# Attention and mixture-of-experts FFN on one core: expert outputs summed in PSUM instead of one by one on VectorE

**Profile.** How to read it: one execution, slowest core, us unless ns; L and a number is a source line. 1 busy time by engine, 2 the same in 40 slices (tenths; PEclk the granted TensorE clock), 3 DMA queues, 4 the chain that set the end, 5 groups by cost and what they waited for, 6 DMA issues and landing times. The chain is left out here.

```text
span 153.9 us, 4090 instructions
## 1 busy us (share of the span) xinstructions
PE 130.5 (85%) x1379; PEld 95.3 (62%) x1379; DVE 132.2 (86%) x511; ACT 82.2 (53%) x159; POOL 63.4 (41%) x129
## 2 busy tenths in 40 slices
PE   0384593579999998799999999978999999999991
PEld 0263483435775665355687767756777878778770
DVE  4699999679598889999989999999999997796773
ACT  3269198468044116727899805795873244744320
POOL 8319326198988568975923122426200000000000
PEclk9999567559999879999999999999999999999999
DMA  4999366021111002000000000000200020002002
GB/s 145 286 271 229 71 169 159 12 44 33 19 38 42 9 18 51 8 8 0 0 4 6 0 0 4 0 0 0 75 0 0 2 72 0 2 0 72 0 0 68
DMA packets 13284, 7.38 MB, mean 48 GB/s; under 512 B 1696, under 2 KB 12976, under 8 KB 13264
## 3 DMA queue, kind: packets, MB, share of 16 engines
q1 hardware_dynamic: 12816, 6.83, 18.2%
q10 hardware_dynamic: 448, 0.30, 0.6%
HBM read 4.83 MB, written 1.05 MB: 38 GB/s over the span
## 5 line engine op out<-in xcount | busy, mean ns | idle before, releaser
L1500 DVE SCALAR_TENSOR_TENSOR xs<-bank,comb,xs 128x128 f32<-128x128 f32 x128 | 35.9, 342 | 5.5 <-PE bank L1015 5.4
L1015 PEld LDWEIGHTS bank<-w,hh 128*128 128x128 f32 x280 | 35.5, 191 | 6.4 <-issue 1.6
L1015 PE MATMUL bank<-w,hh 128*128 128x128 f32 x280 | 37.3, 278 | 0.6 <-DVE xs L1500 0.4
L996 PE MATMUL bank<-xnT,w 128*128 128x512 f16 x120 | 31.5, 379 | 0.9 <-DVE hh L1481 0.9
L653 ACT ACTIVATE hh<-bank 128x512 f32<-128x512 f32 x36 | 21.0, 594 | 19.6 <-PE bank L996 19.4
L960 PEld LDWEIGHTS bank<-vx,ct 64*64 64x64 f32 x512 | 16.2, 134 | 4.3 <-issue 2.7
L960 PE MATMUL bank<-vx,ct 64*64 64x17 f32 x512 | 17.8, 208 | 0.2 <-DVE ct L1336 0.2
L996 PEld LDWEIGHTS bank<-xnT,w 128*128 128x128 f16 x120 | 11.3, 98 | 8.2 <-issue 1.7
L409 POOL TENSOR_TENSOR kw<-vx,tok 128x128 f32<-128x128 f32 x32 | 12.6, 425 | 5.8 <-DVE tok L1326 3.4
L916 PE MATMUL bank<-qblk,kT 128*64 128x512 f16 x96 | 14.2, 410 | 0.6 <-issue 0.4
L1336 DVE SCALAR_TENSOR_TENSOR ct<-bank,dd 128x512 f32<-128x512 f32 x16 | 10.9, 685 | 2.0 <-PE bank L916 1.6
(11 more groups left out here) (135 smaller groups left out, 232.6 us busy)
## 6 DMA issues: line engine op xcount, KB each, us to landing
xs<-in_x SPq DMA_DIRECT2D x4, 256.0 KB, 5.7
cx<-in_ctx SPq DMA_DIRECT2D x4, 256.0 KB, 6.0
qblk<-qT SPq DMA_DIRECT2D x32, 32.0 KB, 2.0
w<-in_w SPq DMA_DIRECT2D x2, 512.0 KB, 4.5
mr<-in_mr SPq DMA_DIRECT2D x2, 384.0 KB, 7.1
out<-xs SPq DMA_DIRECT2D x3, 256.0 KB, 2.3
gl<-in_gl SPq DMA_DIRECT2D x1, 384.0 KB, 5.3
mr<-pm SPq DMA_DIRECT2D x12, 8.0 KB, 1.9
```

What stands on the lines that cost most here:

```text
L996: ins = pe.matmul(pH[e % 2][:, :], w12[:, u, e], xnT2[:, f % 2, v], start=(i == 0), stop=(i == 2))
L1015: ins = pe.matmul(pO[n % 2][:, t * P:(t + 1) * P], hh[:, e, t * P:(t + 1) * P], w2[:, e], start=True, stop=True)
L1500: ins = V.scalar_tensor_tensor(ob[:, a], src[:, t * P:(t + 1) * P], comb[:, f % 2, t, e:e + 1], (ob if e else x2)[:, a], ALU.mult, ALU.add)
```

**Old kernel.**

- median of 3 runs: 155.47 us (155.13 to 156.13)
- profiled execution: 155.67 us, span 153.9 us
- TensorE matmuls busy: 130.5 us (85%)
- VectorE busy: 132.2 us (86%)
- ScalarE busy: 82.2 us (53%)
- GpSimd busy: 63.4 us (41%)
- 105 to 150 us of the span: TensorE busy: 44.1 of 45 us
- the same stretch: VectorE, ScalarE, GpSimd busy: 39.0, 24.3, 2.5 us
- granted TensorE clock after 95 us: 1.00

**Reference program.**

```python
# x: (8, 256, 128) fp32 = 2048 tokens of width 128
x = x + _L0_xattn_ref(_layernorm(x), ctx, ctx, ...)
x = x + _L0_ffn_ref(_layernorm(x), ...)

# _L0_ffn_ref, E = 8 experts, K = 2, F = D = 128
logits = xf @ router_w
probs = jax.nn.softmax(logits, axis=-1)
topw, topi = jax.lax.top_k(probs, K)
combine = jnp.zeros((n, E)).at[jnp.arange(n)[:, None], topi].add(topw)
h = jax.nn.silu(jnp.einsum('nd,edf->nef', xf, w1))
ye = jnp.einsum('nef,efd->ned', h, w2)
routed = jnp.einsum('ne,ned->nd', combine, ye)
gate, up = split(xf @ shared_gate_up)
shared = jax.nn.silu(gate) * up @ shared_down
return routed + jax.nn.sigmoid(xf @ shared_gate_w) * shared
```

**Patch.** Groups 1 to 3 no longer go through `accumulate`. Group 0 does as before.

- The token's weight is applied to the hidden values: the weights of a group are transposed (`turn_comb`), copied (`comb_copy`), written to a DRAM tensor and read back with each expert's row broadcast over all 128 partitions (`spread`, nine transfers of 256 KB a group). `silu` now works in place in PSUM, and VectorE multiplies it by that row into `hh` (`multiply`); for the shared expert a second product brings in the up half. `hidden(f, e+2)` waits for this product.
- `mixed_down` sums all experts in one PSUM bank, with `w2` stationary and 512 tokens moving. In group 1 it is one fp32 matmul of 512 columns an expert. In groups 2 and 3 `w2` and the weighted hidden values are split into two half-precision parts and three matmuls are made; the high part comes from ScalarE for even experts (`hidden_high`) and from VectorE for odd ones (`odd_high`), the low part from GpSimd (`hidden_low`), which also splits `w2` once (`w2_planes`).
- The sum is copied out of PSUM (`copy_back`), transposed back (`turn_back`), and added to the residual (`add_back`). In group 3 experts 7 and 8 are left in fp32 with tokens on partitions (`late_down`, `last_down`), added in PSUM to the transposed sum of the others.
- Router work of groups 2 and 3 is pulled together: one switch of ScalarE's table to Exp and back serves both. VectorE makes the products 0 and 1 of group 1 ahead of `token_stats(6)` and `accumulate(0, 7)`.

```diff
--- before.py
+++ after.py
...
+LAST = 7
...
-        ex = sb("ex", [P, GRP, NS])
+        ex = sb("ex", [P, 2, GRP, NS])
...
+        qflat = qblk[:, :].rearrange("p k a h s -> p (k a h s)")
+        bc = qflat[:, 0:2 * NS * WIDE].bitcast(f32).rearrange("p (e w) -> p e w", e=NS)
+        hl = qflat[:, 2 * NS * WIDE:(2 * NS + 6) * WIDE].rearrange("p (k u w) -> p k u w", k=3, u=2)
+        yT = qflat[:, (2 * NS + 6) * WIDE:(2 * NS + 8) * WIDE].bitcast(f32)
+        cT = wk[:, :].rearrange("p n s -> p (n s)")[0:NS, 0:WIDE]
+        w22 = w1[:, :].rearrange("p n d -> p (n d)")[:, 0:NS * D].bitcast(f16)\
+            .rearrange("p (u e d) -> p u e d", u=2, e=NS)
+        xnT = (xnT2[:, 0], xnT2[:, 1], xnT2[:, 0],
+               gl[:, 0:2 * WIDE].bitcast(f16).rearrange("p (u w) -> p u w", u=2))
+        combs = nc.dram_tensor("combs", (NF, NS, WIDE), f32, kind="Internal").ap()
...
+            def spread(f):
+                sp.wait_ge(combT_copied, f)
+                sp.dma_start(combs[f], cT).then_inc(combs_out, 16)
+                sp.wait_ge(combs_out, 16 * f)
+                for e in range(NS):
+                    if f == 1:
+                        sp.wait_ge(scores_done, TPB * (B - 3 + e // 4))
+                    else:
+                        sp.wait_ge(mul_ready, NS * (f - 2) + e + 1)
+                    sp.dma_start(bc[:, e], combs[f, e:e + 1].to_broadcast([P, WIDE])).then_inc(bc_in[e], 16)
...
+            spread(1)
             store(0)
+            spread(2)
+            spread(3)
             store(1)
             store(2)
             store(3)
...
+            def w2_planes():
+                pool.wait_ge(ffn_in, 16 * 4)
+                pool.wait_ge(w1_lo, W1P)
+                for i in range(0, NS, 3):
+                    link(G.tensor_copy(w22[:, 0, i:i + 3], w2[:, i:i + 3]))
+                for i in range(0, NS, 3):
+                    ins = G.tensor_tensor(w22[:, 1, i:i + 3], w2[:, i:i + 3], w22[:, 0, i:i + 3], ALU.subtract)
+                ins.then_inc(w2_split, 1)
+
+            def hidden_low(f, e):
+                n = NS * (f - 2) + e
+                if e % 2:
+                    pool.wait_ge(hi_odd, (NS // 2) * (f - 2) + e // 2 + 1)
+                else:
+                    pool.wait_ge(hi_even, (NS - NS // 2) * (f - 2) + e // 2 + 1)
+                G.tensor_tensor(hl[:, n % 3, 1], hh[:, e], hl[:, n % 3, 0], ALU.subtract).then_inc(lo_ready, 1)
...
+            w2_planes()
+            for e in range(NS):
+                hidden_low(2, e)
+            for e in range(LAST):
+                hidden_low(3, e)
...
             def silu(f, e):
                 act.wait_ge(hid_done, NH * f + e + 1)
-                if f >= 1:
-                    act.wait_ge(down_done, NS * (f - 1) + e + 1)
-                A.activation(hh[:, e], pH[e % 2][:, :], ACT.Silu).then_inc(silu_ready, 1)
+                A.activation(pH[e % 2][:, :] if f else hh[:, e], pH[e % 2][:, :], ACT.Silu).then_inc(silu_ready, 1)
+
+            def comb_copy(f):
+                act.wait_ge(combT_done, f)
+                if f >= 2:
+                    act.wait_ge(combs_out, 16 * (f - 1))
+                A.copy(cT, pX[0:NS, :]).then_inc(combT_copied, 1)
+
+            def hidden_high(f, e):
+                n = NS * (f - 2) + e
+                act.wait_ge(mul_ready, NS * (f - 1) + e + 1)
+                if n >= 3:
+                    act.wait_ge(down_done, NS * 2 + n - 2)
+                A.copy(hl[:, n % 3, 0], hh[:, e]).then_inc(hi_even, 1)
+
+            def copy_back(f):
+                act.wait_ge(down_done, NS * f + (NS if f < NF - 1 else LAST))
+                if f >= 2:
+                    act.wait_ge(turned, f - 1)
+                A.copy(yT, pO[f % 2][:, :]).then_inc(yT_ready, 1)
...
+            comb_copy(1)
...
             silu_table()
             silu(1, 0)
             silu(1, 1)
+            normalise_again(6)
             silu(1, 2)
-            normalise_again(6)
+            normalise_again(7)
             silu(1, 3)
+            xn_high(3)
             silu(1, 4)
-            normalise_again(7)
             silu(1, 5)
             exp_table()
             router_exp(2)
+            router_exp(3)
             silu_table()
             silu(1, 6)
+            comb_copy(2)
             silu(1, 7)
             silu(1, 8)
-            xn_high(3)
+            comb_copy(3)
             silu(2, 0)
             silu(2, 1)
+            copy_back(1)
+            hidden_high(2, 0)
             silu(2, 2)
             silu(2, 3)
+            hidden_high(2, 2)
             silu(2, 4)
             silu(2, 5)
+            hidden_high(2, 4)
...
+            hidden_high(3, 6)
             silu(3, 8)
-            act.wait_ge(acc_ready, NF * NS)
+            copy_back(3)
+            act.wait_ge(acc_ready, NS + NF - 1)
             act.dma_start(o_v[:, NT - TPB:NT, :], ob[:, NT - TPB:NT]).then_inc(out_done, 16)
...
                     pe.wait_ge(decay_ready, TPB * (EARLY - 1) + e + 1)
+                elif f == 0:
+                    pe.wait_ge(silu_ready, e - 1)
                 elif e >= 2:
-                    pe.wait_ge(silu_ready, NS * f + e - 1)
+                    pe.wait_ge(mul_ready, NS * (f - 1) + e - 1)
+                elif f == 1 and e == 0:
+                    pe.wait_ge(silu_ready, NS)
+                elif f == 1:
+                    pe.wait_ge(up_ready, 1)
                 elif e == 0:
-                    pe.wait_ge(silu_ready, NS * f)
+                    pe.wait_ge(gated, f - 1)
                 else:
-                    pe.wait_ge(up_ready, f)
+                    pe.wait_ge(mul_ready, NS * (f - 1))
                 for i, (u, v) in enumerate(PAIR):
-                    ins = pe.matmul(pH[e % 2][:, :], w12[:, u, e], xnT2[:, f % 2, v],
+                    ins = pe.matmul(pH[e % 2][:, :], w12[:, u, e], xnT[f][:, v],
                                     start=(i == 0), stop=(i == 2))
                 ins.then_inc(hid_done, 1)
 
             def down(f, e):
                 n = NS * f + e
+                if f:
+                    mixed_down(f, e)
+                    return
                 if e < E:
                     pe.wait_ge(silu_ready, n + 1)
                 else:
-                    pe.wait_ge(up_ready, f + 1)
+                    pe.wait_ge(up_ready, 1)
                 if n >= 2:
                     pe.wait_ge(acc_ready, n - 1)
                 elif n == 0:
...
                     pe.wait_ge(ct_ready, TPB * EARLY)
                 else:
                     pe.wait_ge(tok_ready, 2)
-                if n < NF * NS - 1:
-                    for t in range(GRP):
-                        ins = pe.matmul(pO[n % 2][:, t * P:(t + 1) * P], hh[:, e, t * P:(t + 1) * P], w2[:, e],
-                                        start=True, stop=True)
-                    ins.then_inc(down_done, 1)
+                for t in range(GRP):
+                    ins = pe.matmul(pO[n % 2][:, t * P:(t + 1) * P], hh[:, e, t * P:(t + 1) * P], w2[:, e],
+                                    start=True, stop=True)
+                ins.then_inc(down_done, 1)
+
+            def mixed_down(f, e):
+                out = pO[f % 2]
+                if e == 0:
+                    if f == 1:
+                        pe.wait_ge(acc_ready, E)
+                    elif f == 2:
+                        pe.wait_ge(acc_ready, NS)
+                        pe.wait_ge(w2_split, 1)
+                    else:
+                        pe.wait_ge(yT_ready, f - 2)
+                if f == 1:
+                    pe.wait_ge(mul_ready, e + 1)
+                    ins = pe.matmul(out[:, :], w2[:, e], hh[:, e], start=(e == 0), stop=(e == E))
                 else:
+                    n = NS * (f - 2) + e
+                    end = E if f < NF - 1 else LAST - 1
+                    pe.wait_ge(lo_ready, n + 1)
+                    for i, (u, v) in enumerate(PAIR):
+                        ins = pe.matmul(out[:, :], w22[:, u, e], hl[:, n % 3, v],
+                                        start=(e == 0 and i == 0), stop=(e == end and i == 2))
+                ins.then_inc(down_done, 1)
+
+            def late_down():
+                pe.wait_ge(mul_ready, NS * (NF - 2) + LAST + 1)
+                pe.wait_ge(acc_ready, NS + 2)
+                pe.wait_ge(ti_ready, B)
+                pe.wait_ge(combT_copied, NF - 1)
+                for t in range(GRP):
+                    s = slice(t * P, (t + 1) * P)
+                    pe.matmul(late[t][:, 0:P], hh[:, LAST, s], w2[:, LAST], start=True, stop=False)
+
+            def last_down():
+                pe.wait_ge(yT_ready, NF - 1)
+                pe.wait_ge(mul_ready, NS * (NF - 1))
+                for t in range(GRP):
+                    s = slice(t * P, (t + 1) * P)
+                    pe.matmul(late[t][:, 0:P], yT[:, s], ident, start=False, stop=False)
+                    pe.matmul(late[t][:, 0:P], hh[:, E, s], w2[:, E], start=False, stop=True).then_inc(late_done, 1)
+
```

(237 more changed lines are left out.)

33 lines of the change are left out of this document (17 added, 16 removed).

**Predicted.** TensorE was taken to bound the kernel from about 107 us to the last down product. The terms, -1 + 1.2 + 1 + 1.5, were summed to about 2.5 us slower; forecast 157.6 us, range 153.6 to 161.0.

**Outcome.** The kernel now needs 4.3% more time.

The changed kernel takes 162.34 us (median of 4 runs, 161.5 to 163.34); the kernel before took 155.8 us beside it (155.13 to 156.13). The ratio is 1.0428, 95% interval 1.0354 to 1.0502: slower by about 6.5 us. The profiled execution has a span of 160.2 us, against 153.9 us before.

What follows compares the result with a forecast made beforehand.

Steps and rivals of the forecast that it cites:

- had not been the bound: VectorE, per expert: four accumulations become one product of 0.68 us; no gain counted, as VectorE's accumulations were mostly covered.
- TensorE bounds the kernel: From about 107 us to the last down product; each expert costs 1.54 us of hidden and down matmuls, back to back.
- Saved matmul time: Sixteen half-precision down products save 3.8 us, group 1 about 0.3 us; after added turns and fp32 products, about 1 us less.
- The first down waits 1.4 us more: Start of group 1: the first down waits for an accumulation now behind two products; 1.4 us more, entered as 1.2 us.
- The table switch holds back a product: near 1 us: ScalarE's switch to Exp and back (2 x 1.28 us) delays a product that a hidden product needs: near 1 us.
- The first down product of group 2: Start of group 2: it needs SiLU, product, copy out, high and low part in series; near 1.5 us idle.
- GpSimd's low part: At 128x512, at most twice the 0.67 us of 128x256: 1.3 us an expert, as long as TensorE's 1.3 us.
- The tail: After the last hidden product: stays as it is, by estimate.

**Why the prediction was wrong.**

The prediction was 157.6 us, with a range up to 161.0 us; the kernel took 162.34 us. The direction, slower by over 1%, came true; the size did not.

**The main cause.** The stretch of group 1, from its third hidden product to the first of group 2, grew from 13.1 to 21.4 us. TensorE was idle for 5.0 us of it, against 0.5 us before, and got about 2 us of matmuls that had stood later or are new (a down product, group 3's logits, two turns of weights). The idle time is in the main VectorE's serial order: its products now stand between TensorE's matmuls, and group 3's router work, most of which came in group 2 before the change, has to pass through it in group 1 too. Two runs show it from two sides. With nothing but the low part of group 3's input moved ahead of one accumulation and one choice on VectorE, the stretch shrank by 2.6 us and the median to 160.24 us. With group 3's router work put back behind group 1 the stretch shrank to 16.7 us, though 3.0 us of that came back in group 2, for 160.5 us in all.

**The step that failed: VectorE "had not been the bound", so its queue in group 1 had no term.** The sum named two waits in group 1: an accumulation, 1.2 us, and a product behind the table switch, 1 us. It put the router work of group 3, which the change pulls in there, at nothing. The trace has 2.32 us of idle TensorE before group 3's logits, for a low part whose input had been ready 2.4 us earlier. Even the sum of VectorE's work would have warned: it had been busy for 12.5 of 13.1 us in that stretch, and after the change had 15.7 us of work there, 2.6 us more than the old stretch was long. In all TensorE's idle time there grew by 4.5 us, where the sum had 2.2 us.

**"TensorE bounds the kernel", so its work was counted.** Right for the kernel before (44.1 of 45 us busy; ScalarE was busy for 22.3 us of these, not 24.3). In group 1 of the changed kernel it did not hold: TensorE was busy for 16.5 of 21.4 us there.

**Saved matmul time, "net about 1 us less".** The term held. In groups 2 and 3 hidden and down product follow each other at 0.65 us each, where the down product had taken 0.89 us, and the stretch fell from 29.2 to 26.2 us; 1.2 us of that is work moved into group 1, so 1.8 us is real. From group 1's third hidden product to the end TensorE is busy for 45.3 us against 44.6 us. The slow clock described below holds about 1.8 us of it, which leaves 1.0 us less by my estimate; the turn of group 1's weights, ahead of this, takes 0.2 us of that back. With fp32 down products in groups 2 and 3 that stretch takes 27.2 us without a wait: the half-precision parts are worth 1.0 us here, not the 3.2 us of their matmul times.

**"The first down waits 1.4 us more".** About right: it waited 1.65 us for the accumulation, after 0.41 us. But removing the wait does not pay. Putting the accumulation ahead of the two first products took it away and left 163.49 us, because the work behind it on VectorE, and with it group 3's turn and logits, came about 1 us later. The wait was a symptom of a queue on VectorE that was full all the way.

**"The table switch holds back a product: near 1 us".** Here it held back group 2's weights instead, which TensorE turns. In the changed kernel this wait is 0.61 us, but the slow clock ahead of it filled the rest: in a kernel with the clock at 1.00 there (the accumulation ahead) the same wait was 2.03 us. TensorE could turn these weights 5.5 us after group 3's logits in four kernels (with the low part ahead, with the accumulation ahead, with matmuls added in the wait, and with fp32 in groups 2 and 3), and 5.8 us after them in the changed one. So the term was about 1 us too small, and it too hangs on the router work of group 3. The switch alone does not explain it: with that router work behind group 1 and the switch for group 2 still there, TensorE had no wait for the weights.

**The first down product of group 2.** Predicted 1.5 us idle, for a chain over ScalarE, VectorE and GpSimd; it waited 1.1 us. About right. GpSimd's low part was put at 1.3 us at most and took 1.21 us, inside the 1.3 us that TensorE needs for an expert.

**The sum itself.** Its terms, -1, 1.2, 1 and 1.5 us, make 2.7 us and not 2.5, and on 155.47 us that is 158.2 us, not the 157.6 us that was forecast. The slip is 0.6 us of a miss of 4.7 us.

**The clock.** The prediction had no term for it. The granted clock was 0.50 from 117 to 119 us and 0.65 in the microsecond on either side, behind the idle time, and a down product took 1.92 us instead of 1.02. It is tempting as the cause of the surplus, and in this profile it isn't: a kernel with the same wait (2.55 us) and the clock at 1.00 behind it needed 11.3 us from group 3's logits to group 2, against 11.6 us with the slow clock, and was no faster. The slow matmuls filled time in which TensorE would have waited for the weights. Where no such wait follows, a slow clock does cost. In two other runs, with matmuls added in the wait and with fp32 in groups 2 and 3, it fell behind the wait for the weights, and from there to group 2 they took 7.1 us against 5.8 us. Why the clock fell at one place in one run and not in another is open, and so is what it did in the executions that were not profiled.

**The tail.** Predicted unchanged; 6.8 us from the last hidden product to the end against 6.5 us.

What stays open: with more of VectorE's order mended the kernel took 159.25 us and TensorE was still idle for 3.4 us in group 1, and how much of this belongs to the table switch, how much to VectorE's order and load, no run separates. A kernel with the old accumulation in group 1 and the new scheme in groups 2 and 3 was not tried.

**What to carry to other kernels.**

When an engine that ran beside the critical one is put between its instructions, count its work stretch by stretch, and then its queue in order. Over the whole kernel VectorE's busy time fell from 132.2 to 129.0 us, but in group 1's stretch it rose from 12.5 to 15.7 us, and its order left TensorE idle for 5 us there. For every instruction that the bound engine newly waits for, list what stands ahead of it in its queue from the moment its inputs are ready; here one such look at the low part of group 3 gives 2.4 us. And when later work has to be pulled forward to feed a new scheme, price it at the place where it lands, which here was a stretch in which VectorE had 0.5 us to spare.

**What the hardware showed beside.**

VectorE's conversion of a 128x512 fp32 tile to half precision, both in SBUF, took 0.43 us four times and 1.28 us three times. The timeline of the changed kernel, of VectorE and then of GpSimd:

```profile
136.58 1.28 DVE L1670 CAST qblk<-hh 128x512 f16<-128x512 f32 x1
...
139.17 0.43 DVE L1670 CAST qblk<-hh 128x512 f16<-128x512 f32 x1
```

```profile
136.42 1.16 POOL L515 TENSOR_TENSOR qblk<-hh,qblk 128x512 f16<-128x512 f32 x1 [0.93 <-ACT qblk L721]
137.94 3.79 POOL L515 TENSOR_TENSOR qblk<-hh,qblk 128x512 f16<-128x512 f32 x3 [0.36 <-DVE qblk L1670]
```

The long one was issued while GpSimd was subtracting (136.42 to 137.58 us) and ended at 137.86 us, 0.28 us after it; the other two long ones also began 0.16 us after a subtraction. It went the other way round too: three of the short ones began together with a subtraction, within 0.02 us, and then that subtraction took 1.42 to 1.44 us instead of 1.16. In each pair one of the two kept its time and the other paid. VectorE's products, which read one operand from PSUM, kept their 0.69 us beside GpSimd. The Trainium skill, page "GPSIMD Engine Reference", section "Specifications", says that GpSimd's SBUF interfaces are shared with VectorE, with contention for VectorE's instructions in a 2-port mode or with two SBUF inputs; the trace agrees for this conversion, at 0.85 us for each of the three long ones, though it does not show the mode. In two of the three cases a hidden product soon after began 0.3 us late (at 138.61 and 152.12 us).

A switch of ScalarE's table cost here what its instruction took: the load ran from 117.61 us for 1.28 us and the next exponential began at 118.91 us.
